# VectorE's branch for wide edge steps: a loop of two tiles in place of sixteen written out

## The edit

In the branch for wide steps, DVE had sixteen tiles written out, with sixteen offsets loaded ahead and the one-hot matrices made two tiles ahead in a ring of four. Now it runs a loop of eight rounds with two tiles each; a tile's matrix is made, its offset loaded, its product waited for and added, before the next tile's begins. PE's branch keeps its form and reads two matrices in turn in place of four.

```diff
-S_RING = 4
...
                             mm = nc.tensor.matmul(psE[j % 2][:, k * P:(k + 1) * P],
                                                   xring[:, h * STEP_TILES + j, k * P:(k + 1) * P],
-                                                  sel[:, j % S_RING, :], start=True, stop=True)
+                                                  sel[:, j % 2, :], start=True, stop=True)
...
-            def make_sel(g, j):
-
-                col = g * STEP_TILES + j
-                nc.vector.tensor_scalar(sel[:, j % S_RING, :], iota[:, 0:P], rel_f[:, bass.ds(col, 1)],
-                                        w_f[:, bass.ds(col, 1)], ALU.is_equal, ALU.mult).then_inc(s_sel, 1)
-
...
                 with dve.If(wide == 1):
-                    offs = load_columns(off_i[0:1, bass.ds(g * STEP_TILES, STEP_TILES)], DVE,
-                                       (NS - 1) * SLOT + GROUP - 1)
-                    for j in range(S_RING // 2):
-                        make_sel(g, j)
-                    for j in range(STEP_TILES):
-                        if j + S_RING // 2 < STEP_TILES:
-                            make_sel(g, j + S_RING // 2)
-                        n = g * STEP_TILES + j
-                        dve.wait_ge(s_edge_mm, n + 1 + MM0)
-                        dve.wait_ge(s_acc, n + ACC0)
-                        win = agg[:, :, bass.ds(offs[j], P)]
-                        nc.vector.tensor_tensor(win, psE[j % 2][:, 0:KC * P].rearrange("p (k n) -> p k n", k=KC),
-                                                win, ALU.add).then_inc(s_acc, 1)
+                    with dve.Fori(0, STEP_TILES // 2) as r:
+                        for i in range(2):
+                            n = g * STEP_TILES + r * 2 + i
+                            nc.vector.tensor_scalar(sel[:, i, :], iota[:, 0:P], rel_f[:, bass.ds(n, 1)],
+                                                    w_f[:, bass.ds(n, 1)], ALU.is_equal, ALU.mult).then_inc(s_sel, 1)
+                            off, = load_columns(off_i[0:1, bass.ds(n, 1)], DVE, (NS - 1) * SLOT + GROUP - 1)
+                            dve.wait_ge(s_edge_mm, n + 1 + MM0)
+                            dve.wait_ge(s_acc, n + ACC0)
+                            dve.sem_inc(s_pass_dve, 1)
+                            win = agg[:, :, bass.ds(off, P)]
+                            nc.vector.tensor_tensor(win, psE[i][:, 0:KC * P].rearrange("p (k n) -> p k n", k=KC),
+                                                    win, ALU.add).then_inc(s_acc, 1)
                     dve.sem_inc(s_parts, 1)
```

## What the kernel has to compute

```python
def _L0_gnn_ref(features, edge_src, edge_dst, edge_weight, W, b):
    msgs = features[edge_src] * edge_weight[:, None]
    agg = jax.ops.segment_sum(msgs, edge_dst, num_segments=N_NODES, indices_are_sorted=True)
    return jnp.einsum('ni,oi->no', agg, W) + b

def _L0_ffn_ref(x, W1, b1, Wg, bg, Wd, bd):
    H = jax.nn.gelu(xf @ W1 + b1, approximate=False)
    probs = jax.nn.softmax((H @ Wg + bg) / TEMP, axis=-1)
    assign = jnp.argmax(probs, axis=-1)
    # of eight experts, each row takes the product H @ Wd[e] + bd[e] of its own, times its probability
    ...

x = x + _L0_gnn_ref(_layernorm(x, axis=-1), src, dst, edge_weight, L0_gnn_W, L0_gnn_b)
x = x + _L0_ffn_ref(_layernorm(x, axis=-1)[None], ...)[0]
```

## Baseline

| what | value |
|---|---|
| time, median of 3 | 2820.1 us (2818.66 to 2824.56) |
| span of the profiled execution | 2820.7 us |
| PE busy | 2418.9 us (86%), 11774 instructions |
| POOL busy | 1847.0 us (65%), 1988 instructions |
| DVE busy | 988.5 us (35%), 2788 instructions |
| ACT busy | 444.4 us (16%), 847 instructions |
| chain that ended last | POOL 46%, PE 31%, issue 17%, DVE 2%, DMA 2% |

### Profiler output for the unedited kernel

How to read it: one execution, slowest core, us unless ns; L and a number is a source line. 1 busy time by engine, 2 the same in 40 slices (tenths; PEclk the granted TensorE clock), 3 DMA queues, 4 the chain that set the end, 5 groups by cost and what they waited for, 6 DMA issues and landing times.

```text
span 2820.7 us, 40486 instructions
## 1 busy us (share of the span) xinstructions
PE 2418.9 (86%) x11774; PEld 1410.7 (50%) x11775; DVE 988.5 (35%) x2788; ACT 444.4 (16%) x847; POOL 1847.0 (65%) x1988
## 2 busy tenths in 40 slices
PE   0468998998889889899899899898998968999998
PEld 0133444444444444444444444444444447888887
DVE  8421333333333323333233333233332463333332
ACT  7000011000111000110001101011100102443442
POOL 0677777777777777777777777777777103555553
PEclk9988999999999999999999999999999989999999
DMA  9433444444444444444444444444444254555553
GB/s 390 151 111 112 149 146 137 120 140 149 147 149 125 126 149 148 147 141 120 138 145 148 147 118 132 148 150 148 143 121 133 90 177 129 184 183 176 183 184 126
DMA packets 153599, 420.32 MB, mean 149 GB/s; under 512 B 33320, under 2 KB 67499, under 8 KB 150880
## 3 DMA queue, kind: packets, MB, share of 16 engines
q0 software_dynamic: 100032, 300.27, 35.8%
q1 hardware_dynamic: 53536, 119.73, 11.4%
HBM read 328.02 MB, written 92.82 MB: 149 GB/s over the span
## 4 chain that ended last, share of the span: by engine, by line
POOL 46%; PE 31%; issue 17%; DVE 2%; DMA 2%; DVEq 0%; ACT 0%; SPq 0%; POOLq 0%; ACTq 0%
POOL big L391 46%; PE psA L519 4%; PE psH L560 4%; PE psA L641 3%; PE psG L641 3%; PE psH L641 3%; PE psE L641 3%; PE psR L503 2%; PE psE L509 1%; DMA src_i<-in_srcT 1%; PE psA L581 1%; PE psA L538 1%; PE psH L631 1%; PE psE L631 1%; PE psA L631 1%
## 5 line engine op out<-in xcount | busy, mean ns | idle before, releaser
L391 POOL DMA_INDIRECT big<-xn_table,src_i x1664 | 1615.2, 971 | 581.5 <-issue 580.0
L519 PE MATMUL psA<-w,ident 128*128 128x512 f32 x1664 | 735.5, 595 | 0.0
L519 PEld LDWEIGHTS psA<-w,ident 128*128 128x128 f32 x1664 | 308.5, 190 | 347.9 <-issue 347.9
L503 PE MATMUL psR<-big,sel_narrow 128*32 128x256 f32 x3328 | 258.7, 464 | 220.9 <-DMA big<-xn_table,src_i 158.6
L454 ACT ACTIVATE hidT<-psH,b 128x512 f32<-128x512 f32 x200 | 137.4, 687 | 1651.6 <-PE psH L560 1651.6
L560 PE MATMUL psH<-xn2T,w 128*128 128x512 f32 x800 | 351.4, 592 | 0.7 <-ACT xn2T L449 0.7
L503 PEld LDWEIGHTS psR<-big,sel_narrow 128*32 128x32 f32 x3328 | 116.0, 128 | 369.0 <-issue 333.5
L877 DVE COPY parts<-psR 128x512 f32<-128x512 f32 x104 | 71.8, 690 | 563.3 <-PE psR L503 562.9
L560 PEld LDWEIGHTS psH<-xn2T,w 128*128 128x128 f32 x800 | 152.1, 190 | 181.5 <-issue 179.2
L509 PE MATMUL psE<-w,ident 128*128 128x512 f32 x416 | 224.2, 664 | 0.0
L405 POOL COPY stage<-rel_f 128x1 int32 (+1 forms) x105 | 19.2, 183 | 250.9 <-DVEq L1065 144.3
(11 more groups left out here) (203 smaller groups left out, 2343.4 us busy)
## 6 DMA issues: line engine op xcount, KB each, us to landing
row_table<-rows SPq DMA_DIRECT2D x25, 2064.0 KB, 7.9
big<-xn_table,src_i POOLq DMA_INDIRECT x1664
big<-in_x SPq DMA_DIRECT2D x10, 1280.0 KB, 17.4
xn_table<-big SPq DMA_DIRECT2D x10, 1280.0 KB, 12.8
big<-in_x SPq DMA_DIRECT2D x25, 512.0 KB
row_table<-big SPq DMA_DIRECT2D x25, 512.0 KB, 3.9
big<-in_Wd SPq DMA_DIRECT2D x8, 1024.0 KB, 11.9
hidT<-in_dstT SPq DMA_DIRECT2D x2, 840.0 KB, 30.3
```

What stands on the lines that cost most here:

```text
L391: nc.gpsimd.indirect_dma_start(out=xring[:, h * STEP_TILES + j, :], out_offset=None, in_=xn_dram[:, :], in_offset=bass.IndirectOffsetOnAxi ...
L503: mm = nc.tensor.matmul(psQ[j * LANES:(j + 1) * LANES, o * C:(o + 1) * C], sel_narrow[:, t, :], xring[:, t, :], start=(odd == 0), stop=(od ...
L519: nc.tensor.matmul(psA[0][:, :], ident[:, :], w1[:, 0, 0:512], start=True, stop=True)
```

## A guess before measuring

GpSimd's gathers were taken to set the pace, 2121.8 us from 76.91 to about 2199 us, untouched by DVE's pauses; with the second stage's code unchanged, a gain of 0 to 3 us gave 2819.5 us, range 2814.5 to 2824.5 us.

## Timing with the edit

Change in run time: -0.42%.

The kernel takes 2806.92 us after the change (2806.25 to 2809.68, 5 runs), against 2820.1 us before: ratio 0.9958, 95% interval 0.9945 to 0.997. That is a gain of 13.2 us, small but clear of the noise.

What follows compares the result with a forecast made beforehand.

Steps and rivals of the forecast that it cites:

- no difference as the likeliest case: Whole kernel: a time within 0.2% of before, chance 0.86; faster by over 0.2% had 0.09, slower 0.05.
- The branch that is rewritten does not run: DVE's wide branch: all 104 profiled steps are narrow, so no instruction that does work is removed, added or moved.
- What is left is the length of the jump: DVE's program: the long stretch that every narrow step jumps over becomes short, within the pause before `place`, 2.92 us on average.
- A shorter jump may take up to 1 us off each step: Pause between a step's end and the next `place`: even 1 us off each would be 104 us of idle time.
- What the jump saves only makes VectorE wait longer for TensorE's sums: Edge steps: DVE already stands 5.42 us on average until PE's sums are there; time saved lengthens that wait.
- GpSimd sets the pace of the gathers and is never held up: Gather stage: 1664 gathers, each after a fixed 0.30 us pause, take 1615.2 + 506.6 = 2121.8 us from 76.91 us.
- VectorE's pauses don't enter that sum: Gather stage: DVE's pauses do not enter the gathers' 2121.8 us, which end at about 2199 us.
- Only the few handoffs behind the last gather could gain, 0 to 3 us: Behind the last gather: two or three steps gain at most 1 us each, 0 to 3 us in sum.
- The way to a slower kernel, 0.1 us a tile in the second stage: Second stage, 105 tiles: moved code lengthens DVE's pauses by 0.1 us a tile, 10.5 us, giving 2831 us.

## Review

### Why the prediction was wrong

The forecast was 2819.5 us, in a range of 2814.5 to 2824.5 us, with no difference as the likeliest case. The kernel took 2806.92 us.

**The main cause.** VectorE and GpSimd collide, and the change moved the collisions. In the 25 group steps, which take 512 finished nodes each through the layer's product and norm, an add of two SBUF operands, 1.23 us long, stops a gather of GpSimd that begins shortly behind the add's start, until the add is over. With the wide branch shorter, VectorE's jump over it takes 70 ns less (206 and not 276 ns), its copy to `aggs`, the first operation of a group step, ends sooner and retimes the gathers, and the add, which waits for TensorE, slips past the start of a gather. Adds that cost a gather 0.9 us or more fell from 14 to 1 of 24. The time that gathers take above their undisturbed 946 ns fell from 41.1 to 27.4 us. Those 13.7 us are most of the 16.4 us between the two profiled executions, whose medians differ by 13.2 us. With the add left out, the kernel takes 2803.44 us with the old branch and 2805.17 us with the new one: the change's gain is gone.

**The branch that is rewritten does not run.** Right. Both profiled executions have 40486 instructions, and none of the wide branch's work is in them.

**What is left is the length of the jump.** Right. With 77 instructions that never run put into the new wide branch, the jump took 276 ns again and the kernel 2820.23 us.

**A shorter jump may take up to 1 us off each step.** Its size was 70 ns at the jump, and 88 ns a step in the idle time before `place`, VectorE's first operation of an edge step. The bound was wide, but that did no harm.

**What the jump saves only makes VectorE wait longer for TensorE's sums.** The idle time before `place` fell by 9.1 us, from 304.0 to 294.9 us, but the wait behind it did not grow: 563.3 us before, 562.3 us after. The stage itself had become 14 us shorter.

**GpSimd sets the pace of the gathers and is never held up.** The first half is right: over the eight kernels that were run, the gathers' busy time goes from 1597.2 to 1623.7 us, and the rest of the profiled span moves within 4.5 us. The second half is the step that failed. The prediction looked at the idle time before the gathers (0.30 us each, and 581.5 us in both kernels) and took their busy time of 1615.2 us as a constant. An engine that is stopped inside an instruction shows as busy: a gather that an add stopped counts with all of its 1.97 us. The page had the hint: a mean of 971 ns, while gather after gather in the timeline takes 0.95 us. 1615.2 us less 1664 times 946 ns is 41.1 us above the undisturbed time, and of the 154 gathers over 955 ns all but two, with 0.02 us, overlap an instruction of VectorE.

**VectorE's pauses don't enter that sum.** Wrong, for the same reason. It does not matter that VectorE has slack; when its SBUF operations run decides how long the gathers take. With one more semaphore increment, some 97 ns, in each of the 25 group steps of the kernel after, 2.4 us in all, the time rose by 7.9 us to 2814.78 us. With one in each of all 129 steps it rose by 18.7 us to 2825.66 us, more than the 13.2 us that the long branch had cost.

**Only the few handoffs behind the last gather could gain, 0 to 3 us.** From the start of the last gather to the end, 622.9 us became 620.3 us: 2.6 us in the profiled pair, the size that was forecast. It is not shown that the change did it. The same stretch took 621.7 us without the add before the change and 624.7 us without it after, and 623.0 us with the long jump put back. In any case it was the small part.

**The way to a slower kernel, 0.1 us a tile in the second stage.** It did not happen: that stage is 469 us in both windows.

**What the two engines share.** The gathers and VectorE's operations within SBUF get in each other's way. An add that begins 52 ns or more ahead of a gather stops it for all of the add's length; one that begins 44 ns ahead or less, or behind the gather's start, leaves it alone. A copy to `aggs` that begins 142 to 516 ns behind a gather's start makes it end 117 to 121 ns behind the copy; one that begins later, 528 to 745 ns behind, leaves the gather alone and itself takes up to 932 ns in place of 694.

The Trainium skill's page "SBUF — State Buffer", in "Who interferes with whom", states that VectorE and GpSimd share a pair of ports, taken by whoever issues first for the whole instruction while the other blocks, and that a VectorE instruction with two SBUF inputs contends with a GpSimd one that reads SBUF. By that rule the forecast should have asked what GpSimd's gathers share with VectorE before it called VectorE off the path. The traces agree that each engine can block the other and that, of the additions, those with two SBUF operands do it: of the 24 gathers that begin well within an addition with a PSUM operand, none was lengthened by more than 2 ns. They do not show the gather keeping the ports for all of its 946 ns, since a copy that begins 142 ns into it already goes first. The same page of the Trainium skill, in "A bandwidth-pool intuition that's wrong (but worth ruling out)", gives a DMA that GpSimd issues, blocked by a copy of VectorE, an end about 115 ns behind the copy's. For the copy to `aggs`, which meets a gather under way, the traces agree with 117 to 121 ns; a gather stopped at its beginning ends some 819 ns behind the add.

What stays open: the add does not carry the whole difference. Of the time that the gathers take above 946 ns, the one-hot builds of the edge steps, two SBUF operands as well, account for 11.5 us before and 5.9 us after; in the first edge step behind each group step this part fell from 4.2 to 0.7 us, and the long jump put back took it to 4.1 us. With the add left out it is 1.5 us with either branch, so it depends on the add too. Taking one semaphore increment of 97 ns out of the group steps of the old kernel gained only 4.2 us, although the adds that cost 0.9 us or more fell to two. Each hold-up shifts the gathers behind it, so the parts can't be summed run by run; what is shown is that their total sets the end.

### What to carry to other kernels

Where GpSimd's indirect gathers set the pace, compare their mean duration with that of an undisturbed one in the timeline, and multiply the difference by their number: that is what held-up gathers cost, here by VectorE's operations within SBUF, and no idle column shows it. Look then for long VectorE operations with both operands in SBUF (here 1.23 us of add in each group step; leaving it out gained 16 us before the change and 2 us after), and take them out, or give them a PSUM operand, rather than trust to their timing. No run here tried a PSUM operand in this add's place; the additions that have one lengthened no gather. A gain like this one depends on tens of ns: the next harmless edit can take it back, as one semaphore increment a step did.

### What the runs showed of the hardware

- Instructions that never run cost time by being jumped over. From VectorE's taken branch to its next instruction are 206 ns with the short wide branch and 276 ns with the long one; with 77 memsets added to the short one it is 276 ns again. The Trainium skill's page "Runtime: NRT & Kernel Launch", in "Instruction fetch mechanics", says that a taken branch to a page outside the fetched ones stalls for a fetch; whether these 70 ns are that, or come from the target's place in memory, no run here tells.
- A copy within SBUF that starts while a gather is under way can lengthen that gather (by 46 to 382 ns in nine group steps of the kernel before) and so sets the beat of those that follow, by which a delay of 70 ns ahead of the copy reaches an add 12 us later.
- The register load of a step's kind, right behind a group step, took 965 ns after the change, 1115 ns before, 1118 ns with the long jump back, and 1432 ns with the delay in every step (medians): a rise of more than the delay itself. Why stays open.
